# Second expert layer: results scaled per tile and added to the stored x by the indirect stores

**Trace summary.** The page is one execution under the profiler, slowest core; times in us unless marked ns, Lnnn a source line. Parts: engine busy times, 40 slices in busy tenths (PEclk is TensorE's granted clock), DMA queues, the critical chain, the costliest instruction groups (busy, mean ns, idle before and its releaser), DMA issues. The chain is left out here.

```text
span 1489.2 us, 35357 instructions
## 1 busy us (share of the span) xinstructions
PE 1299.5 (87%) x10336; PEld 1012.5 (68%) x10336; DVE 865.2 (58%) x2869; ACT 821.1 (55%) x2242; POOL 448.6 (30%) x825
## 2 busy tenths in 40 slices
PE   5898889888449999979999999999999999459991
PEld 3666666666338888868777787878787877336661
DVE  4766566566335645687666767667666767322223
ACT  3887677777335655576555645565555655223332
POOL 6425554454312342530012121121312121322221
PEclk9999999999769999999999999999999999769996
DMA  7943133230043542410000000000000014312215
GB/s 223 365 133 112 54 112 101 68 112 12 12 136 131 198 141 105 122 37 24 12 13 23 11 12 11 14 20 12 23 11 23 0 40 171 125 39 62 64 61 146
DMA packets 45829, 115.03 MB, mean 77 GB/s; under 512 B 9048, under 2 KB 29208, under 8 KB 42044
## 3 DMA queue, kind: packets, MB, share of 16 engines
q1 hardware_dynamic: 38080, 97.26, 20.0%
q0 software_dynamic: 7168, 14.99, 3.1%
q10 hardware_dynamic: 480, 1.64, 0.4%
HBM read 70.42 MB, written 47.65 MB: 79 GB/s over the span
## 5 line engine op out<-in xcount | busy, mean ns | idle before, releaser
L844 ACT COPY b_prob_t<-b_ps_t 128x300 f32<-128x300 f32 x256 | 103.8, 406 | 150.7 <-PE b_ps_t L728 149.0
L836 ACT ACTIVATE b_prob<-b_prob,b_low 100x361 f32<-100x361 f32 x256 | 153.4, 600 | 20.0 <-DVE b_low L984 19.5
L1592 ACT ACTIVATE a_prob<-a_prob,a_low 100x361 f32<-100x361 f32 x256 | 153.3, 601 | 0.2 <-DVE a_low L1735 0.2
L660 PE MATMUL b_ps_p<-b_context_part,b_wk_part 128*128 128x362 f32 x768 | 150.1, 338 | 0.4 <-DVE b_keys_lo L915 0.4
L666 PE MATMUL b_ps_p<-b_wv_part,b_context_part 128*128 128x512 f32 (+1 forms) x576 | 149.7, 404 | 0.0
L1600 ACT COPY a_prob_t<-a_ps_t 128x300 f32<-128x300 f32 x256 | 97.5, 407 | 91.9 <-PE a_ps_t L1494 77.5
L984 DVE CUSTOM_DVE_ANT_0 b_prob<-b_ps_s,b_mask_bias 100x361 f32<-100x361 f32 x256 | 124.7, 531 | 38.3 <-PE b_ps_s L716 18.4
L1735 DVE CUSTOM_DVE_ANT_0 a_prob<-a_ps_s,a_mask_bias 100x361 f32<-100x361 f32 x256 | 121.4, 531 | 33.1 <-PE a_ps_s L1484 24.1
L728 PE MATMUL b_ps_t<-ident,b_prob 100*128 100x100 f32 x768 | 118.5, 263 | 12.8 <-ACT b_prob_t L844 9.7
L660 PEld LDWEIGHTS b_ps_p<-b_context_part,b_wk_part 128*128 128x128 f32 x768 | 125.3, 189 | 1.3 <-DVE b_keys_lo L915 0.7
L728 PEld LDWEIGHTS b_ps_t<-ident,b_prob 100*128 100x128 f32 x768 | 78.2, 142 | 59.4 <-issue 40.1
(11 more groups left out here) (307 smaller groups left out, 2641.9 us busy)
## 6 DMA issues: line engine op xcount, KB each, us to landing
rows_in<-zero SPq DMA_DIRECT2D x44, 514.0 KB, 6.1
w<-in_c_fc SPq DMA_DIRECT2D x8, 1024.0 KB, 7.0
w<-in_c_proj SPq DMA_DIRECT2D x8, 1024.0 KB, 5.7
a_context<-in_ctx SPq DMA_DIRECT2D x16, 361.0 KB, 3.6
b_context<-in_ctx SPq DMA_DIRECT2D x16, 361.0 KB
rows_in<-rows_in SPq DMA_DIRECT2D x8, 514.0 KB, 5.4
f_xe<-rows_in SPq DMA_DIRECT2D x8, 514.0 KB
f_xe<-rows_in SPq DMA_DIRECT2D x32, 128.5 KB
```

Source lines behind the costliest of these rows:

```text
L660: ins = nc.tensor.matmul(bank[:, 0:LN2], w_parts["k"][a][:, k, t * P:(t + 1) * P], cx_parts[s][b][:, k, :], start=m == 0, stop=m == DK * l ...
L836: nc.scalar.activation(prob[0:S, k, 0:L], prob[0:S, k, 0:L], ACT.Exp, bias=low[0:S, k:k + 1], scale=-1.0, accum_out=total[0:S, k:k + 1]).t ...
L1592: nc.scalar.activation(prob[0:S, k, 0:L], prob[0:S, k, 0:L], ACT.Exp, bias=low[0:S, k:k + 1], scale=-1.0, accum_out=total[0:S, h:h + 1]).t ...
```

**Starting point.**

| | before |
|---|---|
| time, median of 3 runs | 1462.42 us (1462.33 to 1463.84) |
| profiled execution, span | 1489.2 us |
| TensorE busy | 1299.5 us (87%) |
| VectorE busy | 865.2 us (58%) |
| ScalarE busy | 821.1 us (55%) |
| GpSimd busy | 448.6 us (30%) |
| second experts, first rows in to last result landed | 1315.9 to 1465.4 us |
| DMA busy share, 1352 to 1442 us | 0.21 |
| DMA busy share, 1466 to 1489.2 us | 0.82 |
| granted clock, 1352 to 1442 us | 1.00 |
| TensorE busy, 1466 to 1489.2 us | 0.0 us |

**Computes.**

```python
def _L1_ffn_ref(x, router_w, router_b, routing_weights, W1, b1, W2, b2):
    ...
    logits = xr @ routing_weights
    probs = jax.nn.softmax(logits, axis=-1)
    top_vals, top_idx = jax.lax.top_k(probs, TOP_K)
    gates = jnp.sum(jax.nn.one_hot(top_idx, NUM_EXPERTS, dtype=x.dtype) * top_vals[..., None], axis=1)
    hmid = jnp.einsum('th,ehd->etd', xr, W1) + b1[:, None, :]
    hmid = jax.nn.gelu(hmid)
    y = jnp.einsum('etd,edo->eto', hmid, W2) + b2[:, None, :]
    out = jnp.einsum('te,eto->to', gates, y)
    ...
...
x = x + jnp.tanh(g_xattn[1]) * _L1_xattn_ref(...)
x = x + jnp.tanh(g_ffn[1]) * _L1_ffn_ref(_layernorm(x, axis=-1), ...)
```

**Patch.** The rows of the second router get a 258th column, the gate's weight of this row and expert. The weights are computed for each pair during the attention (one exponential per batch on ScalarE, four small operations on VectorE), and GpSimd copies them into the rows. The kernel stores x to `out` pair by pair during the attention. In the experts, VectorE multiplies each tile of results by its column of weights, and the indirect store adds (`compute_op=ALU.add`) to `out`, of which each token's row is named twice, by tiles of two experts. The load back, the weighting and the addition on the engines, and the final store of x are gone. `out` is 512 rows longer, where the results of unused rows of tiles go; the host takes the first 1,600. Each store still waits for the one before it. GpSimd's copies into `top`, `chosen` and `picked` fall away.

```diff
-WIDE = (D + 1, D + 1)
+WIDE = (D + 1, D + 2)
...
+            spare = T["top"]
+            self.ex, self.denom, self.under = spare[:, 0:2, :], spare[:, 2, 0:2], spare[:, 3, 0:2]
+            self.weight = spare[:, 4:6, 0:2]
+            self.ex_ready, self.weighed = Counted(nc, nm + "ex_ready", 1), Counted(nc, nm + "weighed", 1)
...
+            v.tensor_scalar(self.under[r, :], self.best[r, :, 0], -1.0, None, ALU.mult)
...
+    def weigh_exps(self, act, j):
+
+        act.wait_ge(self.hot_ready.sem, self.hot_ready.at(j, 1))
+        for s in range(2):
+            ins = self.nc.scalar.activation(self.ex[0:S, s, :], self.best[0:S, s, :], ACT.Exp, bias=self.under[0:S, s:s + 1],
+                                            accum_out=self.denom[0:S, s:s + 1])
+        ins.then_inc(self.ex_ready.sem, 1)
+
+    def weigh(self, dve, j, again=None):
+
+        v, r = self.nc.vector, slice(0, S)
+        dve.wait_ge(self.ex_ready.sem, self.ex_ready.at(j, 1))
+        dve.wait_ge(self.rowed.sem, self.rowed.at(j, 1 if again is None else 2))
+        self.own.link(dve, v.reciprocal(self.denom[r, :], self.denom[r, :]))
+        self.own.link(dve, v.tensor_scalar(self.weight[r, 0, :], self.denom[r, :], self.T["gate"][r, 3:4], None, ALU.mult))
+        v.tensor_copy(self.column(self.rows, D + 1), self.weight[r, 0, :])
+        second = self.weight[r, 1, :] if again is None else self.column(again, D + 1)
+        v.tensor_tensor(second, self.weight[r, 0, :], self.ex[r, :, 1], ALU.mult).then_inc(self.weighed.sem, 1)
+
+    def column(self, rows, c):
+        return rows[0:S, 0:2 * self.wide].rearrange("p (s w) -> p s w", s=2)[:, :, c]
...
-        ids = rows[0:S, :].rearrange("p (s w) -> p s w", s=2)[:, :, D]
-        self.pool_own.link(pool, self.nc.gpsimd.tensor_scalar(ids, self.T["ids"][0:S, :], float(2 * (j % 2) + (j // 2) * Centre.width + k * B * S), None,
-                                                              ALU.add))
+        if self.n:
+            ids, first = self.T["unique"][0:S, 0, :], 2 * S * j
+        else:
+            ids, first = self.T["ids"][0:S, :], 2 * (j % 2) + (j // 2) * Centre.width + k * B * S
+        self.pool_own.link(pool, self.nc.gpsimd.tensor_scalar(self.column(rows, D), ids, float(first), None, ALU.add))
+
+    def number_all(self, pool, j, again):
+
+        pool.wait_ge(self.rowed.sem, self.rowed.at(j, 1 if again is None else 2))
+        self.number(pool, j, 0, self.rows)
+        if again is not None:
+            self.number(pool, j, 1, again)
 
     def scatter(self, pool, rows_in, j, again=None):
 
-        if again is not None:
-            self.number(pool, j, 0, self.rows)
-            self.number(pool, j, 1, again)
-            pool.wait_ge(self.rowed.sem, self.rowed.at(j, 2))
+        if self.n:
+            pool.wait_ge(self.weighed.sem, self.weighed.at(j, 1))
         for k in range(2):
             rows = again if k and again is not None else self.rows
-            if k and self.n and again is None:
+            if self.n and k and again is None:
                 pool.wait_ge(self.dispatched, 64 * j + 32)
-            if again is None and self.wide > D and (self.n or k == 0):
+                self.pool_own.link(pool, self.nc.gpsimd.tensor_copy(self.column(self.rows, D + 1), self.weight[0:S, 1, :]))
...
+    def chosen_at(i, p):
+
+        if p == Z_AT + 3:
+            return None if isinstance(i, int) and i == 0 else i - 1
+        return i if p == STEPS + LAG_VALUE + 3 else None
...
-                    router.note(pool, i - 1)
+                    router.number_all(pool, i - 1, None)
...
+                    j = chosen_at(i, p)
+                    if j is not None:
+                        router.weigh_exps(act, j)
...
+                    router.weigh(dve, i + unit[3], None if unit[3] else rows_again)
...
+            def store_x(j):
+
+                sp.wait_ge(router.averaged.sem, router.averaged.at(j, 1))
+                for r in (slice(0, EVEN), slice(EVEN, S)):
+                    sp.dma_start(out[0:B * S, :].rearrange("(b s) d -> s b d", s=S)[r, bass.ds(2 * j, 2), :],
+                                 T["x"][r, bass.ds(2 * j * D, 2 * D)].rearrange("p (b d) -> p b d", b=2)).then_inc(x_stored, 16)
+
+            next_loads(0)
+            with sp.Fori(1, PAIRS - 1) as i:
+                next_loads(i)
+                store_x(i - 1)
...
+            store_x(last - 1)
...
+            store_x(last)
...
-    PER = Norm.PER
-    QUARTER = PER * D
-
-    def back(k, q):
-        tile = T["w1_1"] if k else T["xn"]
-        return tile[0:S, q * QUARTER:(q + 1) * QUARTER]
-
-    def load_back(eng, k):
-        for s in range(2):
-            eng.wait_ge(y_out[s], 16 * TILES // 2)
-        rows = Y[k * B * S:(k + 1) * B * S, :].rearrange("(q s b) d -> q s (b d)", q=Norm.GROUPS, b=PER)
-        for q in range(Norm.GROUPS):
-            src = rows[q, :, :]
-            eng.dma_start(back(k, q)[0:EVEN, :], src[0:EVEN, :]).then_inc(back_in[q], 16)
-            eng.dma_start(back(k, q)[EVEN:S, :], src[EVEN:S, :]).then_inc(back_in[q], 16)
-
-    def scale_second(act, q):
-        act.wait_ge(back_in[q], 128)
-        for b in range(PER):
-            o = back(1, q)[:, b * D:(b + 1) * D]
-            ins = nc.scalar.activation(o, o, ACT.Identity, scale=weight[0:S, 1, q * PER + b:q * PER + b + 1])
-        ins.then_inc(scaled, 1)
-
-    def combine(dve):
-        dve.wait_ge(weighed, 2)
-        for q in range(Norm.GROUPS):
-            dve.wait_ge(back_in[q], 128)
-            for b in range(q * PER, (q + 1) * PER):
-                x = T["x"][0:S, b * D:(b + 1) * D]
-                o = back(0, q)[:, (b % PER) * D:(b % PER + 1) * D]
-                ins = nc.vector.scalar_tensor_tensor(x, o, weight[0:S, 0, b:b + 1], x, ALU.mult, ALU.add)
-            last = own.mark(ins)
-            dve.wait_ge(scaled, Norm.GROUPS + q + 1)
-            dve.wait_ge(own.sem, last)
-            x = T["x"][0:S, q * QUARTER:(q + 1) * QUARTER]
-            nc.vector.tensor_tensor(x, x, back(1, q), ALU.add).then_inc(added, 1)
-
-    def exps(act):
-        act.wait_ge(diff_ready, 1)
-        nc.scalar.activation(ex[0:S, :, :], ex[0:S, :, :], ACT.Exp).then_inc(ex_ready, 1)
...
-        load_back(sp, 0)
-
-        pieces = Norm.GROUPS
-        for h in range(pieces):
-            sp.wait_ge(added, h + 1)
-            r = slice(h * B // pieces, (h + 1) * B // pieces)
-            for rows in (slice(0, EVEN), slice(EVEN, S)):
-                sp.dma_start(out[r, rows, :].rearrange("b s d -> s b d"),
-                             T["x"][rows, :].rearrange("p (b d) -> p b d", b=B)[:, r, :]).then_inc(out_done, 16)
-        sp.wait_ge(out_done, 2 * 16 * pieces)
...
+        for s in range(2):
+            sp.wait_ge(y_out[s], 16 * TILES // 2)
 
     def gpsimd(pool):
         def take_aim(t):
             pool.wait_ge(rows_in[t % 2], 16 * (t // 2 + 1))
-            nc.gpsimd.tensor_copy(aim[:, t:t + 1], xe[t % 2][:, D:WIDTH]).then_inc(aimed, 1)
+            nc.gpsimd.tensor_copy(weight[:, t:t + 1], xe[t % 2][:, D + 1:WIDTH])
+            nc.gpsimd.tensor_copy(aim[:, t:t + 1], xe[t % 2][:, D:D + 1]).then_inc(aimed, 1)
 
         def send_back(t):
             s = t % 2
@@ -2528,11 +2524,12 @@
 
                 pool.wait_ge(y_out[1 - s], 16 * ((t + 1) // 2))
             pool.wait_ge(y_ready.sem, y_ready.at(t // 2, s + 1))
-            pool.indirect_dma_start(out=Y[:, :], in_=ye[s][:, :], in_offset=None,
+            pool.indirect_dma_start(out=out[:, :], in_=ye[s][:, :], in_offset=None, compute_op=ALU.add, oob_is_err=True,
                                     out_offset=bass.IndirectOffsetOnAxis(ap=aim[:, t:t + 1], axis=0)).then_inc(y_out[s], 16)
 
         take_aim(0)
         take_aim(1)
+        pool.wait_ge(x_stored, 2 * 16 * PAIRS)
         for t in range(TILES):
             if t + 2 < TILES:
                 take_aim(t + 2)
...
-        load_back(act, 1)
-        act.wait_ge(weighed, 2)
-        for q in range(Norm.GROUPS):
-            scale_second(act, q)
...
+            dve.wait_ge(aimed, 2 * i + s + 1)
             nc.vector.tensor_tensor(ye[s][:, :], ps[6 + s][:, 0:D], b2[:, bass.ds(expert * D, D)],
-                                    ALU.add).then_inc(y_ready.sem, 1)
+                                    ALU.add).then_inc(unscaled, 1)
+            dve.wait_ge(unscaled, 2 * i + s + 1)
+            nc.vector.tensor_tensor(ye[s][:, :], ye[s][:, :], weight[:, bass.ds(2 * i + s, 1)].to_broadcast((P, D)),
+                                    ALU.mult).then_inc(y_ready.sem, 1)
 
         for s in range(2):
             add_b1(0, s)
@@ -2680,7 +2675,6 @@
                 add_b2(i - 1, s)
         for s in range(2):
             add_b2(TILES // 2 - 1, s)
-        combine(dve)
...
-        if WIDE[n] > D:
-            D_[f"by_token{n}"] = nc.dram_tensor(f"by_token{n}", (TOKENS + SLOTS + (B * S if n == 0 else 0), D), F32, kind="Internal").ap()
-        else:
```

(81 more changed lines are left out.)

**Estimate beforehand.** The prediction took TensorE to set the last stage's pace at 4.1 us a tile, with chained stores at its edge. Sum: 1462.4 - 23.8 + 0.5 + 2 (end) + 1 (attention) + 3.5 (chain) = 1445.6 us; predicted 1445, range 1438 to 1464.

**After the run.** Change in run time: +0.28%.

| | before | after |
|---|---|---|
| time, median of 10 runs | 1462.74 us (1458.81 to 1464.22) | 1467.09 us (1465.03 to 1469.62) |
| ratio to before | 1 | 1.0028, 95% interval 1.0017 to 1.0038 |
| profiled span | 1489.2 us | 1464.4 us |
| first to last store of the 32 tiles | 128.6 us | 148.3 us |
| mean gap between two stores | 4.15 us | 4.78 us |

The changed kernel is slower by 0.28%, about 4 us. The two spans can't be subtracted: the profiled execution of before ran its first attention some 26 us longer than the other kernels did (first tile of the first experts transposed at 427.6 us, against 401.7 in the profile after), with a mean granted clock of 0.91 up to there, against 0.94. The stages behind it are compared one by one.

What follows compares the result with a forecast made beforehand.

Steps and rivals of the forecast that it cites:

- The tail of 23.8 us behind the last landing: Behind the last stage: load back, weighting, additions and store of x, all on the path; removing them gains 23.8 us.
- An adding store needs 1 to 1.5 us more: Last stage: each adding store must read its destination before writing, estimated at 1 to 1.5 us more per store.
- The chain of stores: Last stage: chained stores reach 4.1 to 4.6 us a tile, costing 0 to 15 us over about 30 tiles, likely 3 to 4.
- 1 us for each of the last two stores: End of the last stage: the slower adding store costs about 1 us for each of the last two.
- The slack of 1.0 us under TensorE's pace: Last stage: a plain store's chain takes 3.14 us against 4.1 us a tile, leaving only 1.0 us of slack.
- the 3.5 and 2 us: Terms of the sum for the last stage: 3.5 us for the chain of stores, 2 us for the end.
- The weighting costs 0.5 us once: Last stage: VectorE's multiplication per tile fits its gaps of 1.29 and 1.70 us, costing about 0.5 us at the end.
- 0 to 4 us for the small operations in the attention and the stores of x: Attention: the small operations per pair and the store of x there cost 0 to 4 us in all.
- The strongest rival: Last stage: adding stores need over 2 us more, chain 5.2 us or more a tile, about 1475 us; slower overall 0.12.

**Why the prediction was wrong.**

The prediction was 1445 us, faster, within 1438 to 1464; the change made the kernel slower, 1467.09 against 1462.74 us. **The main cause: the stage of the second experts runs at 4.78 us a tile instead of 4.15, 19.7 us more over 31 gaps, and the adding store is the largest part of it. With plain stores in the changed kernel the gap fell to 4.43 us (11.1 of the 19.7 us) and the time to 1453.72 us, 13.4 us less; with four buffers for the tiles' rows instead of two besides, to 4.07 us and 1444.60 us.**

Point by point:

1. *The tail of 23.8 us behind the last landing is removed, and all of it is gained: only in part.* No load back, weighting or final store is left. But GpSimd's queue ends with an instruction DRAIN of 8.5 us (9.1 us with plain stores), which starts at its last indirect store. Before, it ran behind the load back and cost nothing. After, it ends 4.7 us behind the last landing and the kernel waits for it. So 19.1 of the 23.8 us were gained. The prediction left this term out, though the trace of before has the drain, from 1462.8 to 1471.9 us.

2. *An adding store needs 1 to 1.5 us more: right* (landing 3.8 us against 2.4, so 1.4 more). *The chain of stores, each waiting for the one before to land, gets to 4.1 to 4.6 us a tile: right, at the upper end.* With four row buffers, so that nothing else binds, the stores followed each other every 4.59 us. The step that failed is the next: from this range the sum took 3.5 us, near the low end, and 1 us for each of the last two stores, where the chain at its measured pace costs 31 * (4.59 - 4.15) = 13.6 us. The slack of 1.0 us under TensorE's pace was smaller than the middle of the estimate, 1.25 us, so the middle, 31 times 0.25 or some 8 us, would have been the least to put in. The chain was not the only miss: with 13.6 us for it and 1.4 us for the longer last landing, in place of the 3.5 and 2 us, and with the 4.7 us of the drain, the sum gives 1459.8 us, still below before. The changed kernel with four row buffers, where chain and drain are all that is left, took 1460.36 us. What is missing up to 1467.09 us, 6.7 us, is point 3.

3. *The weighting costs 0.5 us once, since VectorE has gaps: wrong.* VectorE did have the time, but the multiplication lengthened a loop through four engines and a load. In that loop stand, for two tiles, the issue of a store (1.55 us), the column copies behind it, the row load that may start only then (2.0 us), TensorE's transpose and down product (0.44 and 1.77 us), the bias, the weighting (0.44 us) and the next store but one. Once round it took 9.39 us, 4.7 a tile. Before, without the weighting and with the shorter issue, it was just short enough for TensorE by an estimate from these rows: the issue gives 0.6 us back (0.98 us for a plain one), the weighting 0.55 and the second column copy some 0.1, so about 8.1 us, twice the 4.1 us of TensorE's pace. It had nothing to spare: in the middle of the stage TensorE waited for rows twice even then, for 2.8 us together, and 21 times, for 13.4 us, in the changed kernel. Taking only the weighting away took 5.1 us off the time and 3.1 us off the stage in its trace, not 0.5; four row buffers, which cut the loop and leave the weighting, took 6.7 us off with adding stores and 9.1 with plain ones. In the last case TensorE sets the pace at 4.07 us a tile with the weighting and the column copies in place. An idle gap of an engine says nothing about a loop that its result closes.

4. *0 to 4 us for the small operations in the attention and the stores of x: right.* From the first tile of the first experts to the first tile of the second it was 888.3 us before and 889.0 after.

5. *The strongest rival, an adding store so slow that the chain takes 5.2 us a tile and the time 1475 us: not met.* The chain stayed at 4.59 us. The kernel became slower, as this rival had it, but by a chain within the estimate, a loop and a drain together.

The budget from the two traces, in us: the gaps of the stage +19.7 (148.3 - 128.6), last store issued to the end -17.7 (8.5 against 26.2), first transpose of the stage to its first store -1.6, stages between the first experts and this one +0.7; together +1.1. The times say about +4. The remaining 3 us are not located: the first attention of the profiled execution before can't be compared, and among the five profiles of the changed kernel and its variants the time up to the first experts alone spreads from 396.3 to 402.2 us.

On the adding store itself: "DMA: Bandwidth & Descriptors" of the Trainium skill (section on the anatomy of one DMA on the GpSimd path) gives about 2.0 us plus the bytes divided by 436e3 for one DMA; for 131,072 bytes that is an estimate of 2.3 us, with which the plain store's 2.4 us agrees. The adding one is at 3.8. The Trainium skill's "Collectives: The Full Stack" (the bandwidth ceiling: the fold count) says of the reduce-scatter between cores that it is not slowed by the addition as such but "because the add needs **two source reads**". Of the adding store here the lines of GpSimd's DMA queue on the profile page (packets, MB, share of 16 engines) show more packets for the same bytes; whether these are a second read is not shown. First the changed kernel, then the one with plain stores:

```profile
q0 software_dynamic: 10240, 15.00, 4.9%
```

```profile
q0 software_dynamic: 7168, 15.00, 3.2%
```

That is (10240 - 7168) / 32 = 96 packets more for each store.

**What to carry to other kernels.**

Before a step is added "in a gap" of an engine, follow its result to the buffer that it frees or the instruction that it lets go, and add up that whole loop against the pace; here a loop over two tiles stood at its limit although TensorE waited for it only twice in mid-stage in the profile before. Where the loop runs through a load, two more buffers may cut it: with four row buffers the changed kernel went from 1467.09 to 1460.36 us. Where stores are chained, the landing plus the time from there to the next issue (3.8 + 0.75 us here) is the pace to set against the compute, and a term at the edge goes into the sum at its middle, not at its favourable end. And look at what runs hidden behind a tail before the tail is removed: here a drain, of which 4.7 us came to light.

**What the runs showed of the hardware.**

- An indirect store of 128 rows of 1 KB took 0.98 us of issue and 2.4 us to landing; with the addition 1.56 and 3.8 us. A copy of one column behind the adding issue shows 0.77 us in the trace instead of 0.20, overlapped with it.
- GpSimd's drain at the end of the block lasted 8.52 us in the three profiles of kernels with adding stores and 9.09 to 9.10 us in the three with plain ones (before among them); it starts with the last store and does not end with its landing.
- The bytes read from HBM on the profile page are 67.16 MB with adding and with plain stores alike, so a read of the destination (32 times 128 KB) isn't seen there; the packets of the queue do differ.
